# Two graph layers on one core: GpSimd waits for TensorE before a group of gathers

### What is the reference?

```python
# layer 1, attention
xl = (x @ W_l + b_l).reshape(-1, H, O); xr = (x @ W_r + b_r).reshape(-1, H, O)
m = leaky_relu(xl[src] + xr[dst] + (edge_attr @ W_e).reshape(-1, H, O), 0.2)
logits = einsum('eho,ho->eh', m, att)
alpha = softmax of logits over the edges of each dst
out = segment_sum(xl[src] * alpha[:, :, None], dst)          # then norm, FFN, norm
# layer 2, convolution over the same edges
f0, f1 = projections of the new x;  e0, e1 = feat0[edge_src], feat1[edge_src]
h = gelu(gelu(edge_scalar @ W_mlp1 / sqrt(8)) @ W_mlp2 / sqrt(64))
w00, w01, w10, w11 = h @ Wp_00, h @ Wp_01, h @ Wp_10, h @ Wp_11
mid = products of w, e0, e1 and edge_attr;  n = segment_sum(mid, edge_dst)
```

### What does the change do?

Two instructions are added ahead of each group's gathers on GpSimd, in both loops: a wait and an increment of a semaphore that nothing else waits for. In the attention the wait is for the projections' sum of the group three back, in the second loop for layer 1 of the same group. The groups gathered ahead of each loop are not touched.

```diff
@@ attention, GpSimd
             def body(k, live):
                 if not live(0) or (not k.turns and k.at < EARLY):
                     return
+                pool.wait_ge(pre_ready, k.back(3).uses())
+                pool.sem_inc(ring.pool_turn, 1)
                 if k.turns or k.at >= NX:
                     pool.wait_ge(msg_ready, k.back(NX).uses())
                     pool.sem_inc(ring.pool_turn, 1)
                 ring.gather(pool, k)
@@ convolution, GpSimd
             def body(k, live):
                 if not live(0) or (not k.turns and k.at < AHEAD):
                     return
+                pool.wait_ge(hid1_ready, k.uses())
+                pool.sem_inc(ahead.pool_turn, 1)
                 if k.turns or k.at >= NX:
                     pool.wait_ge(vals_ready, k.back(NX).uses())
                     pool.sem_inc(ahead.pool_turn, 1)
                 ahead.gather(pool, k)
```

### What does the profiler show before the change?

One profiled execution on the slowest core, in us unless ns is written; L12 is line 12 of the kernel. 1 busy time (PEld: TensorE's weight loads), 2 busy tenths in 40 slices (PEclk: granted clock), 3 DMA queues, 4 the chain that ended last, 5 costly groups with the idle time before them and its releaser, 6 DMA issues. The chain is left out here.

```text
span 4379.6 us, 65825 instructions
## 1 busy us (share of the span) xinstructions
PE 3412.0 (78%) x15016; PEld 2335.2 (53%) x15016; DVE 3203.4 (73%) x10018; ACT 1822.2 (42%) x5130; POOL 3187.2 (73%) x3264
## 2 busy tenths in 40 slices
PE   2878888878887878888478787777778778887886
PEld 2445555545554545555355565555555555655555
DVE  4557777777777777776567777777777777887776
ACT  1455555555555555656622222222222222222222
POOL 5677777777777777777267777777777777777773
PEclk6999999999999999999779999999999999999998
DMA  6655555555555555555112222222222222222221
GB/s 194 187 146 142 139 149 146 142 146 146 146 146 143 145 143 140 147 145 137 37 45 55 55 56 54 55 54 56 54 55 55 56 55 55 56 56 54 56 55 49
DMA packets 395412, 432.49 MB, mean 99 GB/s; under 512 B 195188, under 2 KB 286840, under 8 KB 394889
## 3 DMA queue, kind: packets, MB, share of 16 engines
q0 software_dynamic: 103168, 211.49, 18.5%
q1 hardware_dynamic: 291560, 216.64, 18.4%
q10 hardware_dynamic: 288, 0.04, 0.0%
HBM read 411.18 MB, written 16.65 MB: 98 GB/s over the span
## 5 line engine op out<-in xcount | busy, mean ns | idle before, releaser
L223 POOL DMA_INDIRECT ahead_rows<-feat,ahead_idx x1612 | 1608.7, 998 | 504.5 <-issue 487.6
L176 POOL DMA_INDIRECT ring_rows<-xl,ring_idx x1612 | 1539.8, 955 | 537.4 <-issue 515.6
L1438 PE MATMUL conv_sums_ps<-conv_vals,conv_onehot 128*128 128x256 f32 x3224 | 876.7, 419 | 414.9 <-DVE conv_vals L1532 412.7
L1469 ACT ACTIVATE conv_scaled<-conv_w_ps,c_xT 128x64 f32<-128x64 f32 x1612 | 373.4, 314 | 1478.9 <-PE conv_w_ps L1445 1478.9
L1438 PEld LDWEIGHTS conv_sums_ps<-conv_vals,conv_onehot 128*128 128x128 f32 x3224 | 621.6, 203 | 650.1 <-DVE conv_vals L1532 544.5
L1054 DVE SCALAR_TENSOR_TENSOR attn_leaky<-attn_pre_ps,c_b_r,attn_fifth 128x512 f32<-128x512 f32 x403 | 301.6, 748 | 427.7 <-ACT attn_fifth L934 418.6
L883 PE MATMUL attn_sums_ps<-attn_msg,attn_onehot 128*128 128x136 f32 x3224 | 481.7, 296 | 157.4 <-DVE c_acc_attn L989 153.9
L934 ACT ACTIVATE attn_fifth<-attn_pre_ps,c_b_r 128x512 f32<-128x512 f32 x403 | 276.0, 685 | 759.7 <-PE attn_pre_ps L874 750.4
L1521 DVE TENSOR_TENSOR conv_dots<-ahead_rows,c_xT 128x384 f32<-128x384 f32 x403 | 225.1, 558 | 434.6 <-DMA ahead_rows<-feat,ahead_idx 434.6
L883 PEld LDWEIGHTS attn_sums_ps<-attn_msg,attn_onehot 128*128 128x128 f32 x3224 | 429.5, 202 | 184.6 <-issue 175.1
L938 ACT ACTIVATE attn_far<-c_iota,c_dst_pos 128x128 f32<-128x128 f32 x1612 | 510.3, 390 | 0.6
(11 more groups left out here) (214 smaller groups left out, 4523.4 us busy)
## 6 DMA issues: line engine op xcount, KB each, us to landing
c_xT<-in_attrT SPq DMA_DIRECT2D x403, 256.0 KB
attn_rel<-rel_group SPq DMA_DIRECT2D x403, 126.0 KB
ring_rows<-xl,ring_idx POOLq DMA_INDIRECT x1612
ahead_rows<-feat,ahead_idx POOLq DMA_INDIRECT x1612
ahead_radial<-in_radialT SPq DMA_DIRECT2D x806, 8.0 KB
attn_xr_win<-xr_parts SPq DMA_DIRECT2D x403, 31.5 KB
attn_limit<-limit SPq DMA_DIRECT2D x403, 16.0 KB
ahead_idx<-in_src_tiles SPq DMA_DIRECT2D x403, 2.0 KB
```

Source lines behind the costliest of these rows:

```text
L176: pool.indirect_dma_start(self.rows[:, b, t, :], None, self.q["xl"][:, :], bass.IndirectOffsetOnAxis(ap=self.idx[:, s.slot(2), j * TG + t: ...
L223: pool.indirect_dma_start(self.rows[:, k.slot(U), t, :], None, self.q["feat"][:, :], bass.IndirectOffsetOnAxis(ap=self.idx[b][:, t:t + 1], ...
L1438: last = nc.tensor.matmul(to, onehot[:, g.slot(2), t, :], vals[:, g.slot(2), t, :], start=wins > 1 or t == 0, stop=wins > 1 or t == TG - 1)
L1469: nc.scalar.activation(scaled[:, g.slot(2), t, :], w_ps[:, g.slot(2), t, 0:2 * MUL], ACT.Copy, scale=edge4[:, bass.ds(g.index(TG, t), 1), ...
```

### How long did it take before?

| quantity | value |
|---|---|
| median of 3 runs | 4361.21 us (4346.41 to 4362.16) |
| profiled execution, its own time | 4381.74 us |
| span of the profile | 4379.6 us |
| TensorE matmul busy | 3412.0 us (78%) |
| VectorE busy | 3203.4 us (73%) |
| GpSimd busy | 3187.2 us (73%) |
| ScalarE busy | 1822.2 us (42%) |

### Faster or slower?

Change in run time: +1.0%.

The changed kernel takes 4403.12 us (median of 10 runs, 4380.71 to 4422.68) against 4356.77 us for the kernel before in the same comparison: ratio 1.0101, 95% interval 1.0074 to 1.0128, so 44 us more, between 32 and 56. The profiled execution takes 4407.89 us, 26 us more than that of the kernel before (4381.74); the two traces thus show a little more than half of what the medians show.

The account below looks back on a forecast made before the run. The prediction took GpSimd's back-to-back gathers to bound both loops. Late starts of 28 us in the attention and 9 in the second loop, plus 8 for stalls, gave 45 us on 4361: 4405 us, range 4380 to 4435.

Parts of the forecast that it names:

- GpSimd is the bound: Both loops: GpSimd issues row gathers one after another, about 0.95 us each, 0.30 us between; four gathers, 5.0 us, are the step.
- a lost start is not repaid: Both loops: a gather that starts later can only be repaid if later gathers get cheaper; the change removes no work.
- The size of the attention's loss: Attention's start: group 13 waits for the eleventh sum, taken at 148.83; group 19 starts at about 178.8, 28 us late.
- the new instructions cost nothing: Both loops: the added instructions should vanish in the 0.30 us between gathers.
- The second loop's loss: Second loop's start: group 3 waits for its layer 1, 14 us late, of which 5 to 14 should stay; 9 in sum.
- the strongest way to a smaller loss: Second loop: the gathers' stretch (998 against 955 ns) shrinks, giving back most of the lead lost, for about 4372 us.
- the estimate of 8 us for stalls in the attention's heavier steps: Attention's heavier steps: stalls add about 8 us, estimated from the 1 us margins.
- margins of 1 us: Attention around 1200 to 1400 us: the awaited sum finished 1 to 6 us before its group's first gather.
- the sum's total, 45 us: Whole kernel: 28 + 9 + 8 = 45 us on 4361, about 4405 us; slower by over 0.5% 0.80.

### Why was the prediction right, and which of its terms missed?

The edges come in groups of 512, with four gathers each. The attention's first 13 groups (0 to 12) are gathered during the set-up and have no added wait; group 13 is the first that has one. The main cause: GpSimd's gathers, which follow one another almost without a break, decide when the attention ends, and the change lets the gathers of group 13 start 37 us later (at 148.37 instead of 111.07 us), since they now wait for the projections' sum of group 10. With this one wait alone, and no other in the kernel, it took 4387.39 us, 26 us more than before (ratio 1.0059, 1.0038 to 1.0080); with all the attention's waits 27 us more (17 to 38); with both loops' waits, but only from group 54 of the attention and group 11 of the second loop on, 2 us more, which can't be told from none.

- That GpSimd is the bound, so that a lost start is not repaid, held in the attention. Its gathers start 1.25 us apart; with a start 27.8 us late at group 19 the last of the 1612 gathers came 28.9 us late. It did not hold at the start of the second loop: there VectorE worked from 2241 to 2279 us with no idle time listed in the profile of the kernel before, and the gathers were stretched beside it.
- The size of the attention's loss was foreseen as 28 us: group 13 late until the sum of group 10, then six groups at 5.0 us, less the 9.82 us that the kernel before itself lost on an index load ahead of group 19. In the changed kernel the load is no longer seen: the gap ahead of group 19 is 0.30 us. Group 19 was forecast at 178.8 us and started at 178.33 us; the timings say 26 and 27 us.
- That the new instructions cost nothing held: the gap between gathers stayed 0.30 us, and with 728 of the 790 added pairs in place the time was that of the kernel before.
- The second loop's loss was put at 5 to 14 us of the 14 us late start, with 9 in the sum. It is nearer the low end: the second loop's wait alone made 5 us (from 4 us less to 14 us more), and the loop's 101st gather came 4 to 6 us late. The rest is given back because the gathers of the first steps, up to 2.58 us long when they run beside a VectorE without gaps, are shorter behind the late start: the 38 gathers from the 13th to the 50th are busy for 37.2 us instead of 47.1. The prediction had named such shorter gathers as the strongest way to a smaller loss, about 4372 us or 11 us more. They repay about two thirds of the 14 us in the second loop and none of the attention's 28, and 11 us lie well below the measured 32 to 56.
- The step that failed is the estimate of 8 us for stalls in the attention's heavier steps, drawn from margins of 1 us (in some steps the awaited sum is finished only 1 us ahead of the gather that is to wait for it). In the profile of the changed kernel the waits behind the start sum to 36.5 us in 120 cases, 0.30 us each, the same as the gap without a wait: under 1 us in all. A margin of 1 us was enough.
- So the sum's total, 45 us, came out nearer to the measured 44 us (32 to 56) than its terms deserve. That is luck: 8 us of the sum were not there. The waits of the attention alone and those of the second loop alone add to 27 + 5 = 32 us, at the low end of that interval.
- Of the 12 us between 32 and 44, much goes with TensorE's mean granted clock. Set beside runs of the kernel before with a clock of 0.946 or more (8 runs), the changed kernel at such a clock took 39 us more by the means (2 runs), with the attention's waits alone 29 (3 runs), with the second loop's alone 5 (5 runs). At 0.938 or less (9 runs before) it was 43 us (9 runs), 35 (2 runs) and 14 (1 run). So at an equal clock the parts add up to the whole within 6 us. But 9 of the 12 executions of the changed kernel had the lower clock, against 2 of 9 and 1 of 12 with either part alone; why isn't shown, and the counts are small.

Why gathers are stretched beside VectorE was not tested. In the kernel before, a gather of the second loop that started at 2259.94 us lasted 2.42 us instead of 0.94 and ended 0.2 us ahead of the end of the four comparisons that form VectorE's one-hot matrices (2262.53 us); the next long one, from 2263.92 us, ended within 0.1 us of the end of the next four. The Trainium skill's page "SBUF — State Buffer", section "SBUF: two separate sides", says that GpSimd can't write the descriptors of its DMAs while a VectorE operation in a two-port mode holds the SBUF port pair that the two share. The trace agrees in so far as the six longest gathers of this start each end within 0.2 us of the end of those comparisons; no run here tells which of VectorE's operations is to blame, or whether it ran in such a mode.

### What carries over to other kernels?

Where one engine issues without a break from start to end, look at its first wait, not at its steady ones: a wait that is always met in the loop can bind at the start, where the engine is ahead by its prefetch, and what is lost there stays to the end (28 us in the attention) unless the later issues get shorter for it (as two thirds of 14 us did in the second loop). A throttle that is meant for the steady steps should begin with them. Ahead of such a wait, count what the old kernel already lost a little later (here 9.82 us on an index load), since the new delay swallows it.

### What did the runs show of the hardware that was not expected?

A wait and a semaphore increment ahead of an indirect DMA on GpSimd cost nothing that can be seen when the wait is already met: 728 such pairs left the time at a ratio of 1.0005 (0.9984 to 1.0026), and the gap of 0.30 us ahead of a gather was the same with and without them.

The second loop's length varies from run to run with no change in it. From its first gather to its last it took 2101.4 us in the profile of the kernel before, 2094.4 us with the attention's waits alone and 2079.5 us with the one wait ahead of group 13, with mean gather lengths of 998, 994 and 984 ns. TensorE's mean granted clock over these whole runs was 0.937, 0.935 and 0.944 of its full 2.4 GHz. The times of the kernel before go with the same clock: 4342 to 4351 us in the eight runs with 0.946 or more, 4348 to 4369 us in the eleven with 0.939 to 0.945, 4360 to 4374 us in the nine with 0.938 or less (the profiled execution, also at 0.937, took 4381.74 us). What links the clock to the gathers' length is open. A difference of 20 us between two single traces of this kernel is therefore no finding: with either of the two shorter second loops in place of the one in the profile before, the two profiles would differ by 33 or 48 us and not by 26.
